# Position bias computed on the chip, and weight splitting, norms and the last body put in another order

**Trace summary.** One profiled execution on the slowest core, in us unless ns is written; L12 is line 12 of the kernel. 1 busy time (PEld: TensorE's weight loads), 2 busy tenths in 40 slices (PEclk: granted clock), 3 DMA queues, 4 the chain that ended last, 5 costly groups with the idle time before them and its releaser, 6 DMA issues.

```text
span 584.7 us, 13866 instructions
## 1 busy us (share of the span) xinstructions
PE 533.7 (91%) x5500; PEld 490.2 (84%) x5500; DVE 324.3 (55%) x813; ACT 291.7 (50%) x700; POOL 220.6 (38%) x238
## 2 busy tenths in 40 slices
PE   8767778879999999999999999999999999989895
PEld 6667667778889989999989988998999988989785
DVE  3544654456545765375546764476546654646363
ACT  2235444435654555455554656355545555455322
POOL 4133333323452444444453345343444345325211
PEclk9979979989999999999999999999999999989799
DMA  8545112010001100020002000110001000100000
GB/s 259 82 136 145 48 46 65 19 37 12 10 1 49 48 11 1 15 74 18 1 1 71 26 11 1 37 59 12 1 10 41 11 2 2 40 1 2 2 20 19
DMA packets 15217, 21.12 MB, mean 36 GB/s; under 512 B 2432, under 2 KB 11538, under 8 KB 15122
## 3 DMA queue, kind: packets, MB, share of 16 engines
q1 hardware_dynamic: 14766, 19.65, 11.7%
q10 hardware_dynamic: 388, 0.59, 0.6%
HBM read 16.16 MB, written 5.13 MB: 36 GB/s over the span
## 4 chain that ended last, share of the span: by engine, by line
PE 63%; DVE 10%; POOL 10%; ACT 7%; issue 5%; SPq 3%; DMA 2%; ACTq 0%; DVEq 0%; POOLq 0%
PE psD L424 14%; PE psD L426 11%; PE psD L425 11%; PE psC L555 5%; PE psS L533 5%; PE psT L543 4%; PE psD L441 3%; PE psD L465 3%; POOL prob L1225 3%; POOL sT_lo L1182 3%; DVE sm L1145 2%; ACT PT L796 1%; POOL prob L1238 1%; PE psD L507 1%; DMA btok_rows<-btok 1%
## 5 line engine op out<-in xcount | busy, mean ns | idle before, releaser
L1238 POOL TENSOR_TENSOR prob<-prob,rc 69x552 f32<-69x552 f32 x64 | 70.8, 1106 | 186.9 <-DVE rc L1147 169.4
L424 PE MATMUL psD<-XT_hi,Wqkv_hi 128*128 128x276 f32 x384 | 126.2, 329 | 8.6 <-DVE tokx L837 3.3
L1225 POOL TENSOR_TENSOR prob<-prob,mx 69x552 f32<-69x552 f32 x64 | 72.5, 1132 | 118.8 <-DVE mx L1120 118.8
L426 PE MATMUL psD<-XT_hi,Wqkv_lo 128*128 128x276 f32 x384 | 113.6, 296 | 0.0
L425 PE MATMUL psD<-XT_lo,Wqkv_hi 128*128 128x276 f32 x384 | 113.5, 296 | 0.0
L424 PEld LDWEIGHTS psD<-XT_hi,Wqkv_hi 128*128 128x128 f32 x384 | 74.5, 194 | 15.6 <-DVE tokx L837 3.4
L425 PEld LDWEIGHTS psD<-XT_lo,Wqkv_hi 128*128 128x128 f32 x384 | 74.6, 194 | 0.0
L426 PEld LDWEIGHTS psD<-XT_hi,Wqkv_lo 128*128 128x128 f32 x384 | 74.3, 193 | 0.0
L1115 DVE TENSOR_TENSOR prob<-psS,bias 69x552 f32<-69x552 f32 x64 | 46.2, 722 | 49.9 <-PE psS L533 41.9
L712 ACT ACTIVATE prob<-prob 69x552 f32<-69x552 f32 x64 | 42.6, 666 | 39.9 <-POOL prob L1225 39.4
L1145 DVE TENSOR_REDUCE sm<-prob 69x8 f32<-69x552 f32 x64 | 45.9, 717 | 15.1 <-ACT prob L712 15.1
(11 more groups left out here) (207 smaller groups left out, 1149.1 us busy)
## 6 DMA issues: line engine op xcount, KB each, us to landing
xt<-xp SPq DMA_DIRECT2D x9, 384.0 KB, 3.2
out<-act_f SPq DMA_DIRECT2D x7, 276.0 KB
stage<-wqkv SPq DMA_DIRECT2D x5, 384.0 KB, 4.9
h_res<-h SPq DMA_DIRECT2D x4, 276.0 KB
xt<-h SPq DMA_DIRECT2D x4, 276.0 KB
pos_rows<-posx SPq DMA_DIRECT2D x8, 128.0 KB, 2.9
text<-txt SPq DMA_DIRECT2D x8, 128.0 KB, 2.1
h<-txt SPq DMA_DIRECT2D x8, 128.0 KB
```

The source lines that it names most:

```text
L424: pe.matmul(out_ap, w[0], x[0], start=first, stop=False)
L426: return pe.matmul(out_ap, w[1], x[0], start=False, stop=last)
L1225: pool.tensor_tensor(pr[:], pr[:], mx[m % 2][:].unsqueeze(2).to_broadcast((S, 2 * GB, S)), ALU.subtract).then_inc(shifted, 1)
L1238: pool.tensor_tensor(pr[:], pr[:], rc[m % 2][:].unsqueeze(2).to_broadcast((S, 2 * GB, S)), ALU.mult).then_inc(probs_ready, 1)
```

**Timings so far.**

| What | Value |
|---|---|
| median of three runs | 587.77 us |
| the profiled execution's own time | 586.41 us |
| its span in the profile | 584.7 us |
| TensorE matmul busy (PE) | 533.7 us, 91% |
| VectorE busy (DVE) | 324.3 us, 55% |
| ScalarE busy (ACT) | 291.7 us, 50% |
| GpSimd busy (POOL) | 220.6 us, 38% |
| chain that ended last | PE 63%, DVE 10%, POOL 10%, ACT 7%, issue 5%, SPq 3%, DMA 2% |

**Reference program.**

```python
tok = einsum(patches, W) + b
h = layernorm(concat([cls, tok]) + pos_embedding) * gamma + beta
h = concat([h, txt], axis=1)                       # 32 x 69 x 256
x = layernorm(h)
q, k, v = x @ Wq, x @ Wk, x @ Wv                   # 16 heads of 64
position_bias = rel_bias_table[bucket(key - query)]   # 32 buckets x 16 heads
h = h + softmax(q k^T / 8 + position_bias) v @ Wo
x = layernorm(h)
logits = x @ gate_w; w = softmax(top2(logits))
y_e = (silu(x @ Wu_e) * (x @ Wv_e)) @ Wo_e         # 8 experts of 64
out = h + sum over the two chosen experts of w_e * y_e
```

**Patch.**

- The position bias: the table is put four times on the diagonal of a 128 x 64 tile, and 18 products with shifted 69-column windows of a 128 x 137 one-hot matrix give the bias of four keys each; ScalarE copies it from three PSUM banks. The tiles in DRAM and their transfers are gone.
- The token bias comes through a product with a row of ones instead of a broadcast transfer; the first token product takes its weights in two halves.
- Weight piece i is split in slot i - 5, counted from the start of body 0: ScalarE's copy near the slot's start, VectorE's subtraction at its end.
- The statistics of the front norm move ahead of the sum in slot 3; the top-2 weights move from slot 5 to the end of slot 4.
- In the last body the back rows are made behind the attention work of slot 2, their transposes stand in slot 3, and the gate's transposes and mixing products at the end of slot 6.
- The mixing product has 128 rows, mostly zeros, instead of 16. The filler transposes of the prologue are fewer.

```diff
# slot_jobs
+    if b == LAST and n == 2:
+        second = v
+    if b == LAST and n == 3:
+        first = [("xb", k, 0), ("xb", k, 1)] + first
+    if b == LAST and n == 6:
+        first, second = [], v + [("wT", k, 0)] + [("mix", k, i) for i in range(FT)]
...
-        later = {**{(0, n): [6 + n] for n in range(SLOTS)}, (1, 0): [14], (1, 1): [15], (1, 2): [16]}
-        hi_at = {(-1, 5): [3], (-1, 6): [4], (-1, 7): [5], **later}
-        lo_at = {(-1, 6): [3], (-1, 7): [4], (0, 0): [5, 6], **{k: v for k, v in later.items() if k != (0, 0)}}
+        split_at = {divmod(i - 5, SLOTS): i for i in range(3, len(pieces))}
...
# SyncE
-            for i in range(3):
-                load_piece(i)
+            load_piece(0)
+            sp.wait_ge(table_cleared, 1)
+            for i in range(KEYS):
+                sp.dma_start(table_sb[BUCKETS * i:BUCKETS * i + BUCKETS, HEADS * i:HEADS * i + HEADS], table)\
+                  .then_inc(table_consts, 16)
+            sp.wait_ge(select_ready, 1)
+            sp.wait_ge(wT_cleared, 1)
+            load_piece(1)
+            load_piece(2)
...
-            sp.wait_ge(rel_ready, 1)
-            for i, heads in enumerate(skew_heads):
-                count = heads.stop - heads.start
-                sp.dma_start(skewed[heads, 0:S, :], RT8[heads].unsqueeze(1).to_broadcast((count, S, NREL)))\
-                  .then_inc(skew_stored[i], 16)
...
# TensorE, prologue
-            keep_clock(22, psS[:, 1, :])
+            keep_clock(10)
...
-            pe.matmul(psC[0:HEADS, 0, 0:NREL], table_sb, onehot_sb, start=True, stop=True).then_inc(rel_done, 1)
             dense("tok", 1, 0)
-            keep_clock(8, psS[:, 1, :])
+            for c in range(-(-S // KEYS)):
+                at = KEYS * HEADS * (c % 8)
+                mm = pe.matmul(bias_bank[c // 8][0:S, at:at + KEYS * HEADS], onehot_sb[:, S - 1 - KEYS * c:2 * S - 1 - KEYS * c],
+                               table_sb, start=True, stop=True)
+            mm.then_inc(bias_done, 1)
...
-            keep_clock(36, psS[:, 1, :])
+            keep_clock(32)
...
# ScalarE, prologue and slots
             piece(0)
+            act.wait_ge(bias_done, 1)
+            for i in range(3):
+                lo, hi = 32 * i, min(32 * i + 32, S)
+                last = act.activation(bias[:, :, lo:hi], bias_bank[i][0:S, 0:HEADS * (hi - lo)].rearrange("p (k h) -> p h k", h=HEADS),
+                                      ACT.Copy, scale=1 / SCALE)
+            last.then_inc(bias_ready, 1)
...
                         act.copy(ctxT[0][:, m % PAIRS, :], psC[:, 0, 0:COLS]).then_inc(ctx_hi, 1)
+                    if (b, n) in split_at:
+                        piece(split_at[b, n])
...
-                    for i in hi_at.get((b, n), ()):
-                        piece(i)
...
# VectorE, slots
-                        if m + 2 in (0, 2):
-                            dve.wait_ge(bias_loaded[(m + 2) // 2], 16)
+                        if m + 2 == 0:
+                            dve.wait_ge(bias_ready, 1)
...
+                    if front and n == 3:
+                        front_stats(b + 1, (tile,))
...
-                    for i in lo_at.get((b, n), ()):
-                        piece(i)
                     if alive(m + 2):
                         dve.wait_ge(exp_done, m + 3)
                         dve.tensor_reduce(sm[m % 2][:], prob[m % 2][:], AX.X, ALU.add).then_inc(sum_ready, 1)
...
-                    if front and n == 3:
-                        front_stats(b + 1, (tile,))
                     for j in behind_sum:
                         dense(*j)
...
+                    if back and n == 4:
+                        top2_keep(b - 1)
+                        top2_weights(b - 1)
+                    if (b, n) in split_at:
+                        piece(split_at[b, n])
```

More of the change, by code:

```diff
@@ L39 @@
 BUCKETS = 32
+LAST = GROUPS - 1
+KEYS = P // BUCKETS
 EPS = 1e-5
@@ L122, with build @@
 RUNS_UPTO = [sum(len(RUNS[i]) for i in range(t % 2, t + 1, 2)) for t in range(XTILES)]
-def build(nc, xp, txt, wtok, btok, cls, pos, posx, gamma, beta, wqkv, wo, table, gatew, wup, wdown, onehot, h0, skewed, out):
+def build(nc, xp, txt, wtok, btok, cls, pos, posx, gamma, beta, wqkv, wo, table, gatew, wup, wdown, onehot, h0, out):
     with ExitStack() as ctx:
@@ L151, in build @@
         affine = sb("affine", [P, 2, D])
-        affine_row = sb("affine_row", [1, 2, D])
+        affine_row = sb("affine_row", [1, 3, D])
         ones = sb("ones", [1, P])
@@ L205, in build @@
         pos_of = [pos_rows[:], Q[1][:, 0:D]] + [pos_rows[:]] * (XTILES - 2)
-        onehot_sb = wo_part[0:BUCKETS, 0, 0:NREL]
-        table_sb = wo_part[0:BUCKETS, 1, 0:HEADS]
+        onehot_sb = wo_part[:, 0, 0:NREL]
+        table_sb = wo_part[:, 1, 0:KEYS * HEADS]
         psS, psT, psC, psD = pb("psS", 2), pb("psT", 2), pb("psC", 1), pb("psD", BANKS)
[L211 to L216, removed]
+        table_cleared, affine_consts, cls_consts, table_consts, gate_const = map(
+            sem, ("table_cleared", "affine_consts", "cls_consts", "table_consts", "gate_const"))
+        wtok_loaded = [sem(f"wtok_loaded{i}") for i in range(2)]
+        ones_ready, affine_done, affine_ready, btok_ready = map(
+            sem, ("ones_ready", "affine_done", "affine_ready", "btok_ready"))
+        bias_done, bias_ready, pos_ready = map(sem, ("bias_done", "bias_ready", "pos_ready"))
         pos_loaded = [sem(f"pos_loaded{i}") for i in range(2)]
@@ L293, in build @@
             sem, ("tail_rows_dve", "tail_rows_act", "tail_lo", "tail_down", "tail_out"))
+        bias_bank = [psS[:, 0, :], psS[:, 1, :], psC[:, 0, :]]
+        idle_bank = psT[:, 1, :]
         tail_bank = [psS[:, 0, :], psS[:, 1, :], psT[:, 0, :]]
@@ L356, in _ @@
             sp.dma_start(pos_of[1], posx[P % NPATCH:P % NPATCH + P, :]).then_inc(pos_loaded[1], 16)
+            load_text(0)
             sp.dma_start(onehot_sb, onehot).then_inc(table_consts, 16)
-            sp.dma_start(table_sb, table).then_inc(table_consts, 16)
-            load_text(0)
-            for i in range(3):
-                load_piece(i)
+            load_piece(0)
[7 more added lines that the diff above has]
+            load_piece(2)
             sp.dma_start(gate_f[:], gatew).then_inc(gate_const, 16)
             load_x(2)
-            sp.wait_ge(rel_ready, 1)
-            for i, heads in enumerate(skew_heads):
-                count = heads.stop - heads.start
-                sp.dma_start(skewed[heads, 0:S, :], RT8[heads].unsqueeze(1).to_broadcast((count, S, NREL)))\
-                  .then_inc(skew_stored[i], 16)
[L370 to L374, removed]
+            load_pos(2)
             load_piece(3)
@@ L391, in _ @@
                 if b == 0:
-                    for i in range(6, 9):
-                        load_piece(i)
+                    load_piece(6)
+                    load_piece(7)
                 if b < GROUPS:
@@ L397, in _ @@
                     copy_txt(b + 1)
+                if b == 0:
+                    load_piece(8)
                 if b == 1:
-                    for i in range(15, len(pieces)):
+                    for i in range(14, len(pieces)):
                         load_piece(i)
@@ L404, in _ @@
                 if b == 0:
-                    for i in range(9, 11):
-                        load_piece(i)
+                    load_piece(9)
+                    load_piece(10)
                 if b + 2 < XTILES:
@@ L410, in _ @@
                     load_piece(11)
+                    load_piece(12)
                 if b + 2 < GROUPS:
@@ L413, in _ @@
                 if b == 0:
-                    for i in range(12, 15):
-                        load_piece(i)
+                    load_piece(13)
             for t in range(TILES):
@@ L436, in dense @@
                 if kind == "tok":
-                    if g == 0:
-                        pe.wait_ge(wtok_loaded, 32)
                     pe.wait_ge(x_loaded[int(g == 1)], 16 if g < 2 else 16 * g)
-                    for kt in range(KT):
-                        mm = pe.matmul(ps[:, 0:D], xt[int(g == 1)][:, kt, :], Wtok[:, kt, :], start=(kt == 0),
-                                       stop=(kt == KT - 1))
+                    for i, kt in enumerate((3, 4, 5, 0, 1, 2)):
+                        if g == 0 and i % 3 == 0:
+                            pe.wait_ge(wtok_loaded[kt // 3], 16)
+                        mm = pe.matmul(ps[:, 0:D], xt[int(g == 1)][:, kt, :], Wtok[:, kt, :], start=(i == 0),
+                                       stop=(i == KT - 1))
                 elif kind == "xf":
@@ L528, in scores @@
                 if m == 0:
-                    pe.wait_ge(clsT_ready, 1)
+                    pe.wait_ge(bias_ready, 1)
                 for b in range(GB):
@@ L539, in probs_transposed @@
                 if m == 0:
-                    pe.wait_ge(affine_ready, 1)
+                    pe.wait_ge(clsT_ready, 1)
                 for h in range(2):
```

(109 more changed lines are left out.)

28 lines of the change are left out of this document (9 added, 19 removed).

**Estimate beforehand.** TensorE was taken to set the middle (160 to 500 us), leaving 1 to 2 us there; about 6 us at the start, 10 from the split and 2 in the last body made some 19 us: 569 us, range 561 to 577.

**After the run.** The edit saved 8.5% of the run time.

The kernel takes 538.82 us (537.67 to 539.00) where 588.02 us stood beside it: ratio 0.9147, interval 0.9107 to 0.9187. The profiled execution has a span of 537.3 us instead of 584.7 us.

The account below looks back on a forecast made before the run.

Parts of the forecast that it names:

- The first step that failed: Weight split, from body 0: about 1.2 us a slot for six slots, 0.5 us for some seven more, about 10 us.
- The second step that failed: From 160 to 500 us TensorE sets the pace; earlier front norm and top-2 weights win perhaps 1 to 2 us.
- The start: Before body 0: 4.88 us of TensorE's wait gained, about 2 us from its clock, about 1 us lost; about 6 us.
- The last body: The new order of the last body should be worth 2 us.
- The strongest way to a slower kernel: Early copy holds up PSUM banks in 14 slots, bias copies delay front rows: 591 us; chance of slower 0.03.

**Why the prediction was wrong.**

**The main cause.** The kernel became 49 us faster, where 19 us were forecast. A body is the work of one of the eight groups of images, a slot that of one pair of heads in it. About half of the gain, 24 us, comes from the new order of the weight split: with it alone, the kernel before took 563.86 us instead of 588.33. The place inside the slot is what counts: with copy and subtraction put back to their old places, in the new slots, the changed kernel took 564.97 us instead of 538.82. In the kernel before, VectorE had to subtract a piece ahead of the row sum of the softmax, and that subtraction needed a copy that ScalarE made only at the very end of the slot, behind the value copies, which wait for TensorE. So the sum of the next pair could start only when TensorE had nearly finished the slot. In slot 1 of body 1, the timeline of the kernel before shows it at its longest (start, duration, engine, line, operation; in brackets the idle time before it and what ended that):

```profile
117.22 0.66 ACT L712 ACTIVATE prob<-prob 69x552 f32<-69x552 f32 x1
...
123.77 0.69 DVE L816 TENSOR_TENSOR Wdown_lo<-act_f,Wdown_hi 128x512 fp32r<-128x512 f32 x1 [4.96 <-ACT Wdown_hi L660]
124.38 0.72 DVE L1145 TENSOR_REDUCE sm<-prob 69x8 f32<-69x552 f32 x1
```

The exp was done at 117.88 and its sum began at 124.38, 6.5 us later. In the changed kernel the exp of this slot was done at 97.23 and its sum began at 97.59. In slots 0 to 3 of body 0 the sum began 2.91 us behind its exp before, and 0.03 to 0.47 us behind it after.

**The first step that failed: the split was priced by its work, 10 us forecast, 22.5 measured.** The prediction saw the right chain in body 0 (slots of 7.11 us, with copy and subtraction of a piece ahead of the sum), but took its price from the work of the two: some 1.2 us a slot in body 0, and 0.5 us for the slots behind, since TensorE has more to do there. The price was the wait for the late copy, and it is longer where TensorE has more to do, because the copy stands behind TensorE's work. With the whole change, slots 1 to 3 of body 0 became 2.0 to 2.3 us shorter, slots 1 and 2 of body 1 3.3 and 4.7 us. With the new split alone, body 0 became 13.3 us shorter and body 1 9.2 us. One more run separates the wait from the work: with the subtraction alone put back ahead of the sum, and the copy left early, the changed kernel took 537.45 us, no loss. So the subtraction's 0.9 us ahead of the sum was not the cost.

**Part of this price is TensorE's clock.** Between 110 and 160 us the granted clock was 0.93 of full speed before and 1.00 after; with copy and subtraction put back it was 0.90, so the fall goes with the waits. An estimate from the mean clocks and spans: time at reduced clock is worth 16.4 us of full speed before ((1 - 0.972) x 584.7) and 5.9 us after. So at most about 10 of the 47 us between the spans are clock. Over bodies 0 and 1 together the granted clock was 0.95 before and 1.00 after; by the same estimate at most 7 of their 26.6 us are clock.

**The second step that failed: TensorE as the limit of the middle, with 1 to 2 us to win there.** The prediction read a matmul busy time of 332.01 in 340 us as a limit. Bodies 2 to 6 gave 15.0 us, 3.0 us each on average, with the busy time then at 336.08 of 340. TensorE did 3732 products instead of 3574 in the same stretch, and its weight loads rose from 306.41 to 317.32 us. The Trainium skill says as much in "Perfetto Trace Analysis", section "Identifying the Most-Contended Engine": matmul busy time is no good measure of the distance to the peak, since matmuls are pipelined, and the share of weight loads is better. This trace agrees: the weight loads' 90% (306.41 of 340) left room that the matmuls' 98% hid. Three parts of the change found it, each shown by taking it back alone from the changed kernel (538.82 us):

- The front norm ahead of the sum: 548.65 us without it, 10 us. Behind the sum, the norm's statistics and VectorE's wait for GpSimd's part of them held up the next softmax, 1.5 us of slot 4 in each of bodies 2 to 6. The prediction named this part and gave it 1 to 2 us together with the top-2 weights. No run took the top-2 weights back alone; the slot that they left, slot 5, is as long as it was (8.50 and 8.52 us).
- The mixing product over 128 rows: 545.88 us with 16 rows, 7 us. 4.2 us are slot 6, six times 0.7 us. Another 3.0 us are a fall of the clock in the last body, behind a wait that both kernels have, so they are not shown to be the product's own. The prediction put this part at nothing, without a reason.
- The high parts of two expert tiles ahead of the exp in slot 7: 543.67 us without it, 5 us, 1.0 us in each of bodies 1 to 5. Behind the exp they made GpSimd's low parts late, and TensorE's down products waited for these. This move was not in the list of the change, and the prediction has no term for it.

The times lost by the three in bodies 2 to 6 sum to 16.0 us (7.7, 3.6 and 4.7) against the 15.0 us won, so they account for it; the surplus lies in slot 7, which became 0.2 us longer with the high parts put back (8.8 us) than it was before the change (8.6 us).

**The start: 6 us predicted, 3.5 measured between these two profiles.** The prediction took the wait for the bias as gained (4.88 us of TensorE's time), and some clock. The wait of 8.03 us for the bias is gone, and the granted clock of the stretch behind it (34 to 42 us) is 1.00 instead of 0.62. But the first scores start at 29.70 instead of 26.04 us, 3.7 us later, where 1 us was allowed. Much of this lies in the first two token products, which took 2.86 us each before; in the timeline of the changed kernel both together take 7.60 us. Before and after:

```profile
7.60 2.86 PE L441 MATMUL psD<-Wtok,xt 128*128 128x256 f32 x12
...
11.11 2.86 PE L441 MATMUL psD<-Wtok,xt 128*128 128x256 f32 x12
```

```profile
9.18 7.60 PE L441 MATMUL psD<-Wtok,xt 128*128 128x256 f32 x24
```

The trace shows how: in the changed kernel the first ten of the 24 instructions start 0.43 us apart, those from 13.81 us on 0.22 us, the pace of nearly all 24 before. So these ten ran at half pace, and the 18 bias products come only behind them. That TensorE was still at the lower of its two clock levels is read from this pace alone; the granted clock of the profile stands at 1.00 there. The run with the new split alone has the old prologue, and there too the first token product took 5.49 us, and body 0 began at 45.8 us. So a beginning at half pace needs no new prologue, and the kernel before was lucky in its profile. An estimate from these beginnings puts the start's gain between 3.5 us (43.5 to 40.0, where only the second began at half pace) and 5.8 us (45.8 to 40.0, where both did), so the 6 us were about right. All six profiles with the new prologue begin at half pace, though; whether its fewer filler transposes have a part in that stays open. Among the runs that share the changed kernel's prologue and its early copy, body 0 began between 37.1 and 40.0 us. No run put the old way of the bias back alone.

**The last body** was forecast at 2 us, and body 7 with the tail became 2.3 us shorter. No run took its new order back alone, so that the number fits may be chance. The strongest way to a slower kernel that the prediction named, that the early copy would hold up the query and key copies and so the PSUM banks, did not come about: in body 0 the copy stands ahead of them, at 51.90 us, and the slot takes 5.1 us instead of 7.11.

**What to carry to other kernels.**

When an engine has a fixed order of work, look for an instruction that waits for a late step of another engine and stands ahead of one that the next round needs: price it by the idle time before it, not by the work. Moving the producer to an early place in the slot was worth 27 us here (564.97 to 537.45 us). Once that was done, moving the consumer behind the next round's instruction won nothing more (538.82 us). A matmul busy share of 98% need not be a limit: it left 3.0 of 64.0 us in each body here. Compare slots with the same work: slots 1 and 2 took 11.29 and 10.30 us in body 1 and 8.00 and 5.56 us in body 2, and the longer ones hid a wait.

**What the runs showed of the hardware.**

A product with 16 rows between products with 128 rows cost more here than one with 128 rows, though 112 of those are zeros: it started 0.22 instead of 0.13 us behind the product before it, and two of them took 0.44 instead of 0.30 us until the next operation. In the kernel before, the 16-row products start 0.20 to 0.22 us behind their predecessors. The Trainium skill, "TensorEngine Tiling (Array Packing)", section "Key Properties", says that a change of the tiling mode drains TensorE. The gaps would fit that, but no row here shows that a product with 16 rows is such a change.

The same wait of 1.49 us, in two kernels that are alike at this place, was followed by a granted clock of 0.51 (the lower level, 1.2 GHz, for nearly the whole stretch) in one and 1.00 (2.4 GHz) in the other, and made 3.0 us of difference. So when one part is taken back, a fall of the clock can show up in another part, and its price has to be kept apart from that of the part itself.
